# Holding and splitting the weight transfers of two late layers, and warming TensorE less at the start

## What was changed

The 16 transfers of the weights (mask, scales and two copies of the tables among them) become 16 steps of one transfer each, and each step waits for a value product of the search, in the order of `paced_by`. `h_turn`, the first step of a layer on TensorE, waits only for its own layer's transfers. The number of warming matmuls ahead of `x_turn.0` goes from 29 to 4 (the 12 ahead of them stay), and all five lists are new. Some of the second layer's transfers now stand behind `v_mix` steps in SP's list.

```diff
 ORDERS, "PE":
-        x_turn.0+29@0 x_turn.1+2@1 proj.0+3@0 proj.1@1 spread.1.0+10@0 spread.0.0@1 spread.1.1@2 spread.3.1@3 spread.3.0@4
-        max.1.0@01 spread.2.0@5 max.3.0@23 spread.2.1@4 spread.0.1@5 max.2.0+1@23 max.0.0@45 max.2.1@01 max.3.1+4@23 v_proj@6
+        x_turn.0+4@0 x_turn.1+2@1 proj.0+3@0 proj.1@1 spread.0.0+10@0 spread.0.1@1 spread.1.0@2 spread.1.1@3 max.0.0@01
+        spread.3.0@4 max.1.0@23 out_turn@5 spread.2.1@6 spread.2.0@0 spread.3.1@1 gturn.0.0+7@0 max.2.0@45 max.3.0@23
...
 ORDERS, "DVE":
-        ln1_stats.0 ln1_stats.1 ln1_norm.0 ln1_norm.1 weigh squares rem.0 rem.1 low.0 low.1 mirror lay_q.0 lay_q.1 mir_dot
+        ln1_stats.0 ln1_stats.1 weigh ln1_norm.0 ln1_norm.1 squares rem.0 rem.1 low.0 low.1 mirror lay_q.0 mir_dot lay_q.1
...
 ORDERS, "SP":
-        stack.1.2 stack.0.3 stack.1.3 load_layers.0 load_layers.1 load_layers.2 load_layers.3 load_layers.4 load_layers.5
-        v_mix.0.0 v_mix.0.1 v_mix.0.2 v_mix.0.3 v_mix.1.0 v_mix.1.1 v_mix.1.2 v_mix.1.3 store.1 store.2 store.0 store.3
+        stack.1.2 stack.0.3 stack.1.3 load_layers.0.0 load_layers.0.1 load_layers.0.2 load_layers.0.3 load_layers.0.4
+        load_layers.0.5 load_layers.0.6 load_layers.0.7 load_layers.0.8 load_layers.1.0 load_layers.1.1 v_mix.0.0
+        load_layers.1.2 load_layers.1.3 v_mix.0.1 load_layers.1.4 v_mix.0.2 load_layers.1.6 load_layers.1.5 v_mix.0.3 v_mix.1.0
+        v_mix.1.1 v_mix.1.2 v_mix.1.3 store.0 store.2 store.1 store.3

-LOADS = 6
+LOADS, FIRST = (9, 7), (2, 1)
+
+def paced_by(l, i):
+
+    n = 3 * i // 2 if l == 0 else 13 + 2 * i
+    return "pv", n % SLOTS, n // SLOTS
...
-        layer_loads = [(rot[0][:, :, :, :], t["tables"]), (scl[:, :], t["scales"].partition_broadcast(P)), (mask[:, :, :], t["mask"])]
+        layer_loads = [[], []]
+        layer_loads[0] = [(scl[:, :], t["scales"].partition_broadcast(P))]
         for l in range(LAYERS):
-            layer_loads += [(wqkv[l][:, :], t["wqkv"][l]), (wo[l][:, :, :], t["wo"][l].rearrange("(c p) n -> p c n", p=P)),
-                            (w1[l][:, :], t["w1"][l])]
-            layer_loads += [(w2[l][0:n, c, :], t["w2"][l, o:o + n]) for c, (o, n) in enumerate(HCH)]
-        layer_loads.append((rot[1][:, :, :, :], t["tables"]))
+            layer_loads[l] += [(rot[l][:, :, :, :], t["tables"])]
+            layer_loads[l] += [(mask[:, :, :], t["mask"])] if l == 0 else []
+            layer_loads[l] += [(wqkv[l][:, :], t["wqkv"][l]), (wo[l][:, :, :], t["wo"][l].rearrange("(c p) n -> p c n", p=P)),
+                               (w1[l][:, :], t["w1"][l])]
+            layer_loads[l] += [(w2[l][0:n, c, :], t["w2"][l, o:o + n]) for c, (o, n) in enumerate(HCH)]
...
                     elif kind == "h_turn":
                         l, j = ix
-                        for k in range(LOADS):
-                            pe.wait_ge(*upto("load_layers", k))
+                        if name == first_turn[l]:
+                            pe.wait_ge(*upto("load_layers", l, 0))
+                            pe.wait_ge(*upto("load_layers", l, LOADS[l] - 1))
...
                     elif kind == "load_layers":
-                        k, = ix
+                        l, i = ix
                         for a in range(2):
                             sp.wait_ge(*upto("stack", a, QUADS - 1))
-                        for dst, src in layer_loads[3 * k:3 * k + 3]:
-                            sp.dma_start(dst, src).then_inc(s, 16)
+                        sp.wait_ge(*upto(*paced_by(l, i)))
+                        sp.dma_start(*layer_loads[l][i]).then_inc(s, 16)
```

More of the change, by code:

```diff
@@ L69 @@
     "PE": """
-        x_turn.0+29@0 x_turn.1+2@1 proj.0+3@0 proj.1@1 spread.1.0+10@0 spread.0.0@1 spread.1.1@2 spread.3.1@3 spread.3.0@4
-        max.1.0@01 spread.2.0@5 max.3.0@23 spread.2.1@4 spread.0.1@5 max.2.0+1@23 max.0.0@45 max.2.1@01 max.3.1+4@23 v_proj@6
-        gturn.1.0@4 gturn.0.0@5 max.4.0+4@01 st.2.0@45 max.5.0@23 st.0.0+3@01 max.2.2@45 max.5.1+2@23 st.1.0@01 pv.2.0@6
-        max.6.0@45 gturn.1.1@0 gturn.2.0@1 max.4.1@23 pv.0.0@6 st.3.0@45 max.0.1@01 st.5.0@23 max.7.0+1@45 gturn.2.1@6
@@ L74 @@
[L74 to L97, removed]
@@ new lines @@
+        st.1.0+2@01 v_proj@6 max.0.1@45 st.0.0@01 max.5.0@23 out_back@6 gturn.1.0+2@0 max.4.0@45 pv.0.0@1 max.1.1@23 st.2.0@01
+        max.6.0@45 pv.1.0@6 gturn.2.0@2 max.3.1@01 st.3.0@45 max.7.0@23 st.4.0+1@01 max.2.1@45 pv.2.0@6 max.4.1@01 st.5.0@23
+        max.5.1@45 pv.4.0@6 gturn.3.0@0 max.2.2@23 max.0.2@67 gturn.1.1@1 gturn.0.1@4 pv.3.0@5 st.7.0@23 max.5.2@01 st.6.0@45
+        max.6.1@67 pv.5.0@2 max.1.2@45 gturn.2.1@3 st.0.1@67 max.7.1@01 pv.7.0@2 st.2.1@45 max.4.2@67 max.3.2@23 pv.6.0@0
@@ new lines @@
+        st.1.1@45 max.6.2@67 pv.0.1@1 st.3.1@23 max.7.2@45 gturn.0.2@0 gturn.3.1@1 pv.1.1@6 pv.3.1@7 st.4.1@45 max.5.3@23
+        max.0.3@01 pv.2.1@6 st.5.1@45 max.1.3@23 pv.4.1@7 gturn.1.2@6 st.7.1@45 max.4.3@01 pv.5.1@7 st.6.1@23 st.0.2@45
+        max.7.3@67 pv.7.1@0 pv.6.1@1 gturn.2.2@0 att_turn.0@4 st.1.2@67 st.2.2@23 max.2.3@45 pv.0.2@1 pv.1.2@6 gturn.3.2@7
+        wf.0@0 st.3.2@45 st.4.2@23 max.3.3@01 pv.2.2@6 pv.3.2@4 n2_turn.0@5 st.5.2@23 max.6.3@67 st.6.2@01 pv.4.2@5 gturn.0.3@2
+        m1.0.0@3 m1.0.1@6 gturn.1.3@7 st.7.2@01 pv.5.2@5 pv.6.2@6 att_turn.1@2 gturn.2.3@3 m2.0@0 wf.1@1 st.0.3@45 pv.7.2@2
@@ new lines @@
+        st.2.3@01 st.1.3@67 pv.0.3@4 st.3.3@23 n2_turn.1@5 h_turn.0.0@0 pv.2.3@1 gturn.3.3@0 m1.1.1@5 m1.1.0@4 qk.0.0.1@6
+        qk.0.0.0@7 m2.1@5 st.5.3@23 pv.1.3@4 pv.3.3@5 st.4.3@23 st.6.3@01 pv.5.3@7 pv.4.3@2 st.7.3@01 pv.6.3@6 pv.7.3@4
+        att_turn.2@5 h_turn.0.1@7 qkT.0.0.0@6 wf.2@4 qkT.0.0.1@5 qk.0.1.1@7 s.0.0@45 v.0.0@6 n2_turn.2@3 qk.0.1.0@2 m1.2.1@3
+        m1.2.0@0 pT.0.0.0@6 m2.2@3 att_turn.3@1 v.0.1@0 wf.3@1 pT.0.0.1@3 o.0.0.0@7 o.0.0.1@6 qkT.0.1.1@3 h_turn.0.2@1
+        n2_turn.3@2 qk.0.2.1@0 qk.0.2.0@1 m1.3.1@7 m1.3.0@6 qkT.0.1.0@3 oT.0.0@2 m2.3@7 s.0.1@45 v.0.2@6 wo.0.0@7 h_turn.0.3@1
@@ new lines @@
+        pT.0.1.0@3 qk.0.3.0@2 shift.0.0@7 qkT.0.2.0@4 pT.0.1.1@3 qkT.0.2.1@5 qk.0.3.1@1 s.0.2@45 n_turn.0.0@0 o.0.1.0@3
+        o.0.1.1@2 v.0.3@0 mg.0.0.1@3 oT.0.1@2 mg.0.0.2@6 mg.0.0.0@7 pT.0.2.1@4 pT.0.2.0@5 qkT.0.3.0@2 wo.0.1@1 ma.0.0.2@6
+        ma.0.0.0@7 ma.0.0.1@3 shift.0.1@1 o.0.2.1@4 o.0.2.0@5 qkT.0.3.1@3 mlp2.0.0@0 oT.0.2@2 n_turn.0.1@3 s.0.3@45 h_turn.1.0@3
+        mg.0.1.1@2 mg.0.1.2@1 mg.0.1.0@0 wo.0.2@7 ma.0.1.0@6 ma.0.1.1@0 ma.0.1.2@1 shift.0.2@7 qk.1.0.1@3 mlp2.0.1@2 qk.1.0.0@6
@@ new lines @@
+        pT.0.3.1@2 n_turn.0.2@7 pT.0.3.0@4 v.1.0@5 h_turn.1.1@7 mg.0.2.2@0 o.0.3.1@1 o.0.3.0@4 mg.0.2.0@7 qk.1.1.0@2 ma.0.2.2@3
+        mg.0.2.1@4 oT.0.3@7 ma.0.2.0@0 qk.1.1.1@1 wo.0.3@3 ma.0.2.1@0 qkT.1.0.1@4 shift.0.3@3 qkT.1.0.0@0 mlp2.0.2@5 v.1.1@4
+        h_turn.1.2@5 s.1.0@67 n_turn.0.3@3 qk.1.2.1@2 mg.0.3.2@3 mg.0.3.1@5 mg.0.3.0@4 qk.1.2.0@0 qkT.1.1.1@1 ma.0.3.1@3
+        ma.0.3.0@5 ma.0.3.2@4 qkT.1.1.0@3 mlp2.0.3@5 pT.1.0.1@4 h_turn.1.3@5 s.1.1@23 qkT.1.2.1@1 pT.1.0.0@6 qk.1.3.1@7
+        qk.1.3.0@0 o.1.0.1@1 o.1.0.0@6 qkT.1.2.0@5 v.1.2@4 oT.1.0@1 pT.1.1.0@6 pT.1.1.1@5 s.1.2@23 o.1.1.0@5 o.1.1.1@4
@@ new lines @@
+        qkT.1.3.1@1 v.1.3@0 wo.1.0@5 oT.1.1@1 pT.1.2.1@4 shift.1.0@5 qkT.1.3.0@2 pT.1.2.0@3 o.1.2.1@4 s.1.3@67 n_turn.1.0@5
+        wo.1.1@1 o.1.2.0@0 mg.1.0.2@5 mg.1.0.0@4 shift.1.1@1 pT.1.3.1@0 mg.1.0.1@2 pT.1.3.0@3 oT.1.2@6 o.1.3.1@7 o.1.3.0@3
+        wo.1.2@6 n_turn.1.1@7 oT.1.3@3 shift.1.2@2 mg.1.1.0@6 mg.1.1.1@7 wo.1.3@3 mg.1.1.2@4 ma.1.0.0@6 shift.1.3@7 ma.1.1.2@3
+        n_turn.1.2@2 ma.1.0.1@5 ma.1.0.2@6 ma.1.1.0@4 ma.1.1.1@0 mg.1.2.1@1 mg.1.2.2@2 mg.1.2.0@3 mlp2.1.0@5 n_turn.1.3@6
@@ L101 @@
+        ma.1.2.1@7 mlp2.1.1@4 mg.1.3.1@5 mg.1.3.0@6 ma.1.2.0@7 mg.1.3.2@4 ma.1.2.2@3 ma.1.3.1@2 ma.1.3.0@5 ma.1.3.2@4 mlp2.1.2@3
+        mlp2.1.3@2
     """,
     "ACT": """
-        warm load_cols load_ident x_feat.0 x_feat.1 hi.0 hi.1 mid.0 mid.1 lay_k.1 lay_k.3 lay_q_end.3 lay_q_end.2 lay_k.2
-        lay_k.0 gcopy.1.0.0 gcopy.0.0.1 gcopy.1.0.1 gcopy.0.0.0 probs.2.0 probs.0.0 probs.1.0 raw.2.0 gcopy.1.1.1 gcopy.1.1.0
-        gcopy.2.0.0 gcopy.2.0.1 probs.3.0 raw.0.0 probs.5.0 gcopy.2.1.1 raw.1.0 gcopy.2.1.0 probs.4.0 raw.3.0 gcopy.3.0.0
@@ L106 @@
[L106 to L125, removed]
+        warm load_cols load_ident x_feat.0 x_feat.1 hi.0 hi.1 mid.0 mid.1 lay_k.0 lay_k.1 lay_q_end.2 lay_q_end.3 lay_k.2
@@ new lines @@
+        lay_k.3 gcopy.0.0.1 gcopy.0.0.0 probs.1.0 probs.0.0 gcopy.1.0.1 gcopy.1.0.0 raw.0.0 out_copy probs.2.0 gcopy.2.0.1
+        gcopy.2.0.0 probs.3.0 raw.1.0 probs.4.0 raw.2.0 probs.5.0 raw.4.0 gcopy.3.0.0 gcopy.3.0.1 gcopy.1.1.0 gcopy.1.1.1
+        gcopy.0.1.1 gcopy.0.1.0 raw.3.0 probs.7.0 probs.6.0 raw.5.0 gcopy.2.1.0 probs.0.1 gcopy.2.1.1 raw.7.0 probs.2.1
+        probs.1.1 raw.6.0 raw.0.1 probs.3.1 gcopy.3.1.0 gcopy.0.2.1 gcopy.0.2.0 raw.1.1 gcopy.3.1.1 lexp.0 probs.4.1 raw.3.1
+        raw.2.1 probs.5.1 raw.4.1 gcopy.1.2.1 probs.7.1 gcopy.1.2.0 raw.5.1 probs.6.1 probs.0.2 raw.7.1 raw.6.1 att_feat.0
@@ new lines @@
```

(58 more changed lines are left out.)

60 lines of the change are left out of this document (32 added, 28 removed).

## The program it belongs to

```python
# L0_attn_x: (8, 512, 128), one sequence of 512 tokens to a core
x = L0_attn_x
x = _layernorm(x + _L0_attn_ref(x, ...), axis=-1)   # the search
x = _layernorm(x + _L0_ffn_ref(x, ...), axis=-1)    # the two layers

# _L0_attn_ref, 16 heads of 8, 8 value sets:
xn = _ln(x, g1, b1)
score = softmax(einsum('bihd,bjhd->bhij', q / sqrt(HD), k))
out = einsum('bhij,bjrd->bihrd', score, v)
comp = softmax(concatenate([qv, out], -1) @ Ws.T + bs, axis=3)
out = res + _lin((comp * out).sum(axis=3).reshape(b, n, DIM), Wf, bf)
return out + _lin(relu(_lin(_ln(out, g2, b2), Wr1, br1)), Wr2, br2)

# _L0_ffn_ref, twice:
q, k, v = split(shift_token(x) @ wqkv, 3)            # 8 heads of 64
q, k = rotary_xpos(l2norm(q) * qs, l2norm(k) * ksc)
x = x + local_attention(q, k, v) @ wo                # windows of 64
a, g = split(norm(shift_token(x)) * lg + lb) @ w1 + b1, 2)
x = x + (a * gelu(g)) @ w2 + b2
```

## Baseline

| | |
|---|---|
| median of 3 runs | 200.6 us (198.62 to 201.99) |
| profiled execution, its own time | 200.58 us |
| span of the slowest core (core 1) | 198.8 us |
| spans of cores 0 to 7 | 197.2, 198.8, 194.3, 196.9, 197.5, 193.4, 193.6, 198.0 us |
| busy on core 1: PE, DVE, ACT, POOL | 185.0, 149.9, 136.8, 107.2 us |
| PE busy and granted clock, 40 to 60 us | 16.86 of 20.00 us, 0.83 |
| DMA busy share, 10 to 15, 15 to 20, 60 to 80 us | 0.78, 0.18, 0.01 |

### Its profile

How to read it: one execution, slowest core, us unless ns; L and a number is a source line. 1 busy time by engine, 2 the same in 40 slices (tenths; PEclk the granted TensorE clock), 3 DMA queues, 4 the chain that set the end, 5 groups by cost and what they waited for, 6 DMA issues and landing times. The chain is left out here.

```text
span 198.8 us, 6680 instructions; the slowest of 8 cores (193.4 to 198.8 us)
## 1 busy us (share of the span) xinstructions
PE 185.0 (93%) x2545; PEld 134.4 (68%) x2545; DVE 149.9 (75%) x348; ACT 136.8 (69%) x320; POOL 107.2 (54%) x196
## 2 busy tenths in 40 slices
...
GB/s 106 115 284 54 214 124 106 212 235 215 197 49 3 3 3 3 0 3 3 3 17 43 31 26 0 49 8 30 0 43 17 0 5 54 57 5 27 3 0 54
DMA packets 9195, 11.94 MB, mean 60 GB/s; under 512 B 1566, under 2 KB 6216, under 8 KB 9164
## 3 DMA queue, kind: packets, MB, share of 16 engines
...
## 5 line engine op out<-in xcount | busy, mean ns | idle before, releaser
L1097 DVE TENSOR_REDUCE gm<-pair 128x2 f32<-128x1024 f32 x32 | 37.9, 1217 | 9.2 <-PE pair L630 9.1
L630 PE MATMUL pair<-vt,probs 128*64 128x65 f32 x1024 | 36.9, 228 | 3.1 <-issue 3.1
L630 PEld LDWEIGHTS pair<-vt,probs 128*64 128x64 f32 x1024 | 33.1, 141 | 9.2 <-issue 5.9
L838 ACT ACTIVATE probs<-pair 128x1024 f32<-128x1024 f32 x32 | 32.3, 1022 | 5.5 <-PE pair L630 5.1
L1232 POOL TENSOR_TENSOR rn<-rn,neg_half 128x8 f32<-128x8 f32 x16 | 27.1, 1695 | 1.3
L630 PE MATMUL pair<-wqkv,h_t 128*128 128x512 f32 x48 | 24.3, 604 | 0.0
L982 DVE TENSOR_TENSOR work<-pair,rot 128x512 f32<-128x512 f32 x32 | 21.2, 679 | 1.3 <-ACT work L838 1.2
L630 PE MATMUL pair<-heat 128*128 128x512 bf16 x71 | 19.8, 428 | 0.9 <-POOL heat L1241 0.9
L1232 POOL TENSOR_TENSOR work<-work,rn 128x512 f32<-128x512 f32 x16 | 16.6, 1042 | 5.5 <-DVE work L982 4.4
L838 ACT ACTIVATE wexp<-pair,wm 128x128 f32<-128x128 f32 x64 | 17.9, 379 | 2.3 <-DVE wm L1162 2.2
L1312 POOL CAST gb<-gm 128x4 bf16<-128x4 f32 x16 | 3.2, 199 | 23.3 <-DVE gm L1097 23.3
(11 more groups left out here) (163 smaller groups left out, 400.3 us busy)
## 6 DMA issues: line engine op xcount, KB each, us to landing
...
```

The costliest lines, as they stand in the source:

```text
L630: return pe.matmul(b_out, lhsT, rhs, start=start, stop=stop, skip_group_check=True)
L838: return act.activation(dst, src, fn, **kw)
L1097: m = dve.tensor_reduce(gm[:, i % STEP_BUFFERS, s % 2, :], bank("max", s, k), AX, ALU.max, negate=True)
```

## Timing with the edit

Change in run time: -3.3%.

The changed kernel takes 192.94 us (median of 4 runs, 192.67 to 193.19), beside 200.04 us of the kernel before (4 runs, 198.62 to 201.99): a ratio of 0.9665, 95% interval 0.958 to 0.9751, faster by some 6.7 us. Runs in which the cores of one die were granted a lower clock and ran longer, and runs over 1.5% above the fastest of their kernel, are left out of all ratios and of the experiments' times.

A forecast was written before the change was run, and what follows sets the result against it. The prediction took TensorE to bound the kernel, busy 185.0 of 198.8 us. From 200.6 us it took 4 for the earlier start and 5 for the pauses, giving 191.6 us, with a range of 188 to 196.2.

The forecast's parts named there:

- 4 us for the start: Start of the kernel: 25 fewer warming matmuls free 5.3 us, the transpose comes some 5 us earlier, 4 us counted.
- 5 for the pauses: Search: held, single transfers remove most of the 5 us (3.14 us pause, about 2 us lower clock) on cores that pause.
- Pauses of TensorE are instructions that come late behind the weights: Middle of one value product in the search: the 3.14 us pause is TensorE's instructions arriving late behind queued weights.
- The hold is worth about 5 us: Weight transfers during the search: held and single, they leave the queue shallow; the slowest core can win about 5 us.
- The transpose comes some 5 us earlier, and 4 us of it stay: x's first transpose, at 12.62 us: bound by normalization after the cut; part lost waiting for stacks and to spills.
- the wait for the stacks: Slots 4 to 7 of the search: this wait, already 1.12 us, keeps part of the early start from staying.
- The new lists are worth nothing and the layers keep their time: All five lists and the layers: the layers keep their work, and the new lists count as nothing.
- The sum of separate terms: Whole kernel: start and pauses subtracted separately, 200.6 - 4 - 5 = 191.6 us.
- Pauses coming back behind the held transfers: Strongest way to no gain: pauses return at held transfers, some beside the layers, and stacks' wait grows; about 199 us.

## Afterwards

### Why the prediction was right, and where its terms were not

The measured time was 192.94 us, a ratio of 0.9665 (0.958 to 0.9751) to the kernel before; forecast were 191.6 us and a range of 188 to 196.2. The main cause is the one it named first in size: with the weight transfers held, TensorE no longer stands still for want of instructions. The hold alone (with the split into single transfers that goes with it), put into the kernel before, brought 201.01 us to 196.29; taken out of the changed kernel alone, the time rose from 192.94 to 197.78 us. The cut of the warming and shorter layers bring the rest. That the time came so near is in part luck: the two terms forecast, 4 us for the start and 5 for the pauses, would be 9 us ahead of the first exchange of value tiles, but on the slowest core that moved by 5.9 us only, from 102.92 to 96.99; and 1.5 us came from the layers, of which nothing was expected.

- **Pauses of TensorE are instructions that come late behind the weights: right.** All eight cores paused at the same instruction of one value product, up to 3.73 us, with nothing in the profile that ended it. On each core a 16 KB packet of instructions was through 1.3 to 1.4 us before TensorE went on, on core 1 beside 121 packets on the weights' queue in half a microsecond. In the other kernels the pauses came at the same counts of matmuls (some 323, 443, 566 and 933), whatever step stood there. With the hold alone no core paused; with the hold alone taken back, pauses of 0.73 to 2.15 us returned on six cores. The Trainium skill, "Runtime: NRT & Kernel Launch", section "Instruction fetch mechanics", says that the sequencer fetches the program in blocks of 16 KiB through a DMA queue of its own; the 21 packets with 0.34 MB of this trace agree. It calls the cost of crossing a block mostly hidden; the pauses of 0.92 to 3.73 us here differ, and they decide.
- **The hold is worth about 5 us: right.** It was 4.7 us alone, and 4.8 us by the medians (3.6 by the ratios) on top of the rest of the change. Whether it is the spacing of the transfers or their later start that does it, no run separates.
- **The transpose comes some 5 us earlier, and 4 us of it stay: the first part right, the second a little high.** The transpose moved from 12.62 to 7.61 us. It waits for the first half of x, not for the second, whose normalization the forecast took as the bound; the size came out the same. Of these 5.0 us, 3.4 reached the end with the cut alone and 3.6 with the rest of the change in place. The loss was named rightly, the wait for the stacks, but counted as about 1 us, with no cost of the clock. The wait rose to 2.11 us on the slowest core, and the clock was 0.65 and 0.67 in the two stretches of 5 us from 25 us on. Three cores with waits of 2.11 to 2.77 us took 190.7 to 191.4 us, five with 0 to 1.32 us took 186.9 to 187.5. When ten warming matmuls filled the wait, the clock stayed at 1.00 and the cores came within 1.6 us, but the five others lost about 2 us, and the time was 192.12 us, not shown to be shorter.
- **The new lists are worth nothing and the layers keep their time: wrong.** From the first exchange of value tiles to the end the layers took 94.4 or 94.5 us on all eight cores of the changed kernel, 95.8 or 95.9 before. With the hold in the lists of before they stayed at 95.9 us, so the new lists shorten them; which step does it, no run shows. Alone the lists brought 200.07 us to 197.56, with the same 1.5 us in the layers, and with pauses of 1.71 us at most where those of before were up to 3.73. Whether they win or lose in the search isn't shown: with the weights held and the old warming, new and old lists gave 196.49 and 196.29 us on two chips (ratios 0.9782 to 0.9892 and 0.970 to 0.9795).
- **The sum of separate terms:** alone, the hold shortens the time by 2.5%, the cut by 1.5% and the lists by 1.2%, 5.2% in sum; the whole change shortens it by 3.35%. The lists and the hold shorten the same pauses. Without the hold, the cut in the new lists won nothing (197.56 and 197.78 us).
- **Pauses coming back behind the held transfers: they didn't here, but can.** The changed kernel's longest was 0.29 us. With 25 warming matmuls more ahead it was 1.27 us at 67.9 us, 6 us after the second layer's 768 KB were issued. With ten more, ahead of the first maximum that waits for the stacks, it was 1.69 us at 65.4 us.

How long TensorE's block of instructions had been asked for before it landed is not in the profile, so whether the weights ahead of it in the DMA engines or the traffic to memory delayed it stays open. The Trainium skill, "DMA: Bandwidth & Descriptors", section "Queues, rings and completion order", has each DMA engine take turns between its queues packet by packet; no run here shows the turns. Open, too, is why some cores went without a pause: with the new lists alone, an issue of one core was held up for 5.03 us, and none of its pauses was over 0.22 us.
